# Two LoRA products of a macaron block move to another PSUM bank, and their chain is re-timed

## What was changed

The "z" product and the "weights" product (scores spread over the LoRA rows) of chunks 0 and 1 no longer go to banks 5 and 6 but to bank 7. The waits and helper functions that ordered them against the layer-norm transposes go away; in their place the two products join the list of users of bank 7, so each waits for the reader before it, and the next user waits for theirs. In the chain "last" the order becomes logits, scores, z, weights, back (z stood before scores). Chunk 0's chain begins in slot 82 in place of 83, chunk 1's and 2's in 99 and 115 as before. No arithmetic is added or removed.

```diff
-BASE = {"in": (-13, -12, 0, 11), "ssm": (20, 35, 51, 67), "last": (83, 99, 115)}
+BASE = {"in": (-13, -12, 0, 11), "ssm": (20, 35, 51, 67), "last": (82, 99, 115)}
 # PE
-  "last": {"t1": 0, "t2": 4, "logits": 6, "z": 9, "scores": 11, "weights": 13, "back": 17, "a_t1": 20, "a_t2": 24}},
+  "last": {"t1": 0, "t2": 4, "logits": 6, "scores": 10, "z": 12, "weights": 14, "back": 18, "a_t1": 20, "a_t2": 24}},
 # ACT
-  "last": {"rows": 3, "hi": 5, "exp": 8, "z_copy": 10, "out": 12, "zs_hi": 15, "a_rows": 23, "a_hi": 25}},
+  "last": {"rows": 3, "hi": 5, "exp": 8, "out": 11, "z_copy": 13, "zs_hi": 16, "a_rows": 23, "a_hi": 25}},
 # DVE
-  "last": {..., "zs": 14, "add": 18, "a_stats": 20, "a_lo": 25}},
+  "last": {..., "zs": 15, "add": 19, "a_stats": 20, "a_lo": 25}},
 # POOL
-  "last": {"norm": 1, "zs_lo": 16, "a_norm": 21},
+  "last": {"norm": 1, "zs_lo": 17, "a_norm": 21},
...
-        def z_bank(r, c):
-            return SIDE_T1 if r == 2 and c < QC else stage_bank(Z, r, c)
-        def weights_bank(r, c):
-            return SIDE_T2 if r == 2 and c < QC else stage_bank(EW, r, c)
...
             # norm_in
-                if in_loop(n, c) and z_before(t1_slot(n, c)):
-                    pe.wait_ge(s["z_copied"], z_before(t1_slot(n, c)))
             # norm_out
-                if in_loop(n, c) and weights_before(t2_slot(n, c)):
-                    pe.wait_ge(s["zs_ready"], weights_before(t2_slot(n, c)))
...
             # users of bank 7, in the order of their slots
-                          if at == slot and name in ("logits", "scores", "proj", "back")]]
+                          if at == slot and name in ("logits", "scores", "proj", "z", "weights", "back")]]
...
-            side_read = {"logits": "logit_step", "scores": "score_ready", "proj": "resid_ready", "back": "x_lora",
-                         "mix": "mix_read"}
+            side_read = {"logits": "logit_step", "scores": "score_ready", "proj": "resid_ready", "z": "z_copied",
+                         "weights": "zs_ready", "back": "x_lora", "mix": "mix_read"}
...
             # lora_z
-                    pe.wait_ge(s["normalized"], norms_before(t1_slot, last_slot("z", c)))
-                split_matmul(bank[:, z_bank(r, c), :], ...
+                    side_free("z", c)
+                split_matmul(bank[:, stage_bank(Z, r, c), :], ...
             # lora_weights
-                    before_n, before_c = NORMS[norms_before(t2_slot, last_slot("weights", c)) - 1]
-                    pe.wait_ge(s["xn_ready"], nth_hi(before_n, before_c))
+                    side_free("weights", c)
...
-                pe.matmul(bank[:, weights_bank(r, c), :], picks, ...
+                pe.matmul(bank[:, stage_bank(EW, r, c), :], picks, ...
```

More of the change, by code:

```diff
@@ L64 @@
            "ssm": {"t1": 0, "t2": 4, "proj": 10, "inner_t1": 11, "inner_t2": 15, "b_t1": 20, "b_t2": 24, "logits": 30, "scores": 36},
[1 row of a table removed]
[1 row of a table added]
     "act": {"in": {"take_in": 0, "rows": 3, "hi": 5, "exp": 8, "out": 12},
            "ssm": {"rows": 3, "copy": 5, "gelu": 8, "inner_rows": 14, "scale": 16, "b_rows": 23, "hi": 25, "exp": 32, "out": 37},
-           "last": {"rows": 3, "hi": 5, "exp": 8, "z_copy": 10, "out": 12, "zs_hi": 15, "a_rows": 23, "a_hi": 25}},
+           "last": {"rows": 3, "hi": 5, "exp": 8, "out": 11, "z_copy": 13, "zs_hi": 16, "a_rows": 23, "a_hi": 25}},
     "dve": {"in": {"stats": 0, "lo": 5, "pick": 6, "drop": 6, "total": 8, "share": 9},
            "ssm": {"stats": 0, "scan_in": 5, "scan": 6, "resid": 10, "inner_stats": 11, "b_stats": 20, "lo": 25, "pick": 30, "drop": 30, "total": 32, "share": 35},
-           "last": {"stats": 0, "lo": 5, "pick": 6, "drop": 6, "total": 8, "share": 9, "zs": 14, "add": 18, "a_stats": 20, "a_lo": 25}},
+           "last": {"stats": 0, "lo": 5, "pick": 6, "drop": 6, "total": 8, "share": 9, "zs": 15, "add": 19, "a_stats": 20, "a_lo": 25}},
     "pool": {"in": {"norm": 0},
            "ssm": {"norm": 0, "y": 7, "gelu_lo": 9, "inner_norm": 12, "add": 16, "b_norm": 21},
-           "last": {"norm": 1, "zs_lo": 16, "a_norm": 21}},
+           "last": {"norm": 1, "zs_lo": 17, "a_norm": 21}},
 }
@@ L181, in route_at @@
     return ROUTES.index((r, c))
[L184 to L215, removed]
 def picks_before(kr):
@@ L996, in lora_z @@
                     eng.wait_ge(s["zs_ready"], k - 1)
-                eng.activation(glu[:, k % 2, :], bank[:, z_bank(r, c), :], ACT.Copy).then_inc(s["z_copied"], 1)
+                eng.activation(glu[:, k % 2, :], bank[:, stage_bank(Z, r, c), :], ACT.Copy).then_inc(s["z_copied"], 1)
             def lora_hi(r, c):
@@ L1388, in lora_scaled @@
                     eng.wait_ge(s["gelu_lo_ready"], NC)
-                eng.tensor_tensor(z_weighted(r, c), glu[:, k % 2, :], bank[:, weights_bank(r, c), :], ALU.mult)\
+                eng.tensor_tensor(z_weighted(r, c), glu[:, k % 2, :], bank[:, stage_bank(EW, r, c), :], ALU.mult)\
                     .then_inc(s["zs_ready"], 1)
@@ L1865, in _ @@
                           for at, name in loop_steps("pe", chain, c)
-                          if at == slot and name in ("logits", "scores", "proj", "back")]]
+                          if at == slot and name in ("logits", "scores", "proj", "z", "weights", "back")]]
             side_uses = [(name[:3] if chain == "mix" else name,
-                          c if name in ("proj", "back") or chain == "mix" else
+                          c if name in ("proj", "z", "weights", "back") or chain == "mix" else
                           route_at(("in", "ssm", "last").index(chain), c)) for _, name, chain, c in side_uses]
-            side_read = {"logits": "logit_step", "scores": "score_ready", "proj": "resid_ready", "back": "x_lora",
-                         "mix": "mix_read"}
+            side_read = {"logits": "logit_step", "scores": "score_ready", "proj": "resid_ready", "z": "z_copied",
+                         "weights": "zs_ready", "back": "x_lora", "mix": "mix_read"}
             def side_free(name, i):
@@ L1948, in lora_z @@
                 if r == 2 and c < QC:
-                    pe.wait_ge(s["normalized"], norms_before(t1_slot, last_slot("z", c)))
-                split_matmul(bank[:, z_bank(r, c), :], sq_hi[:, 2, :], sq_lo[:, 2, :], xn_hi[:, at], xn_lo[:, at],
+                    side_free("z", c)
+                split_matmul(bank[:, stage_bank(Z, r, c), :], sq_hi[:, 2, :], sq_lo[:, 2, :], xn_hi[:, at], xn_lo[:, at],
                              True, True).then_inc(s["z_ready"], 1)
@@ L1957, in lora_weights @@
                 if r == 2 and c < QC:
-                    before_n, before_c = NORMS[norms_before(t2_slot, last_slot("weights", c)) - 1]
-                    pe.wait_ge(s["xn_ready"], nth_hi(before_n, before_c))
+                    side_free("weights", c)
                 pe.wait_ge(s["score_ready"], route_at(r, c) + 1)
                 picks = sel1[0:TRUE1].bitcast(F32) if r == 2 else sel1[:]
-                pe.matmul(bank[:, weights_bank(r, c), :], picks, score_rows_of(r, c), start=True, stop=True)\
+                pe.matmul(bank[:, stage_bank(EW, r, c), :], picks, score_rows_of(r, c), start=True, stop=True)\
                   .then_inc(s["ew_ready"], 1)
```

## What the kernel has to compute

```python
x = x + 0.5 * L0_ffn(ln(x))    # 16 experts, each token uses 4
x = x + L0_ssm(ln(x))          # scan along the tokens, gelu, projection, inner layer norm
x = x + 0.5 * L0_ffn(ln(x))    # the same 16 experts again
x = x + 0.5 * L1_ffn(ln(x))    # base product + 8 LoRA experts of rank 16, each token uses 2
x = x + L1_attn(ln(x))         # 16 heads, 1024 x 1024 scores per head
x = x + 0.5 * L1_ffn(ln(x))

def L1_ffn(x):
    probs = softmax(x @ gate_w.T)                 # 8 true and 2 null experts
    ew = normalised weights of the top 2          # "scores" in the kernel
    z = einsum('td,erd->ter', x, lora_A)          # "z"
    moe = einsum('ter,te,eor->to', z, ew, lora_B) * 2
    return x @ base_w.T + base_b + moe            # "back" adds both
```

## The kernel as it stood

| | |
|---|---|
| time, median of 3 runs | 738.83 us (737.87 to 740.13) |
| profiled execution, its own time | 740.13 us |
| its span in the profile | 738.3 us |
| PE busy | 657.8 us, 89% |
| ACT busy | 543.0 us, 74% |
| DVE busy | 491.6 us, 67% |
| POOL busy | 287.3 us, 39% |
| mean granted TensorE clock | 0.958 |

### Profiler output for the unedited kernel

One profiled execution on the slowest core, in us unless ns is written; L12 is line 12 of the kernel. 1 busy time (PEld: TensorE's weight loads), 2 busy tenths in 40 slices (PEclk: granted clock), 3 DMA queues, 4 the chain that ended last, 5 costly groups with the idle time before them and its releaser, 6 DMA issues.

```text
span 738.3 us, 11173 instructions
## 1 busy us (share of the span) xinstructions
PE 657.8 (89%) x3623; PEld 382.4 (52%) x3623; DVE 491.6 (67%) x1275; ACT 543.0 (74%) x745; POOL 287.3 (39%) x309
## 2 busy tenths in 40 slices
PE   3898999989998999999986599999999999999847
PEld 2576666667676777676755223343433333333334
DVE  4888988879899899898983334456542444544344
ACT  4766576668767777576572589999999999999722
POOL 3377466776757765554644310122310000000010
PEclk9999999999999999999997579999999999999966
DMA  9100333223322333232312995000059800000000
GB/s 233 57 1 32 114 106 96 91 83 100 98 101 93 100 100 97 86 101 95 98 39 72 189 196 164 1 1 1 1 105 192 162 1 1 1 1 15 15 3 29
DMA packets 31950, 56.64 MB, mean 77 GB/s; under 512 B 4704, under 2 KB 13376, under 8 KB 30384
## 3 DMA queue, kind: packets, MB, share of 16 engines
q1 hardware_dynamic: 30704, 55.48, 28.4%
q0 software_dynamic: 224, 0.34, 0.2%
q10 hardware_dynamic: 960, 0.07, 0.1%
HBM read 35.72 MB, written 3.38 MB: 53 GB/s over the span
## 4 chain that ended last, share of the span: by engine, by line
PE 45%; DVE 15%; issue 14%; POOL 13%; ACT 9%; DMA 1%; SPq 1%; ACTq 1%; DVEq 0%; POOLq 0%
PE bank L2087 15%; PE bank L2065 11%; POOL act_parts L782 8%; PE bank L1784 4%; ACT raw_w L1054 3%; PE bank L1786 3%; PE bank L1785 3%; DVE act L1338 3%; DVE bank L1327 2%; DVE up L1316 2%; POOL rstd L729 2%; DVE stats L1176 2%; PE bank L1932 1%; SPq L641 1%; PE bank L2095 1%
## 5 line engine op out<-in xcount | busy, mean ns | idle before, releaser
L1054 ACT ACTIVATE raw_w<-bank,minus_c 128x1024 f32<-128x1024 f32 x256 | 262.2, 1127 | 13.6 <-PE bank L2087 12.7
L782 POOL TENSOR_TENSOR act_parts<-act,act_parts 128x512 fp32r<-128x512 f32 x128 | 167.8, 1314 | 104.2 <-ACT act_parts L980 102.5
L980 ACT ACTIVATE act_parts<-act 128x512 fp32r<-128x512 f32 x128 | 80.7, 631 | 97.2 <-DVE act L1338 97.0
L1627 DVE TENSOR_TENSOR bank<-bank,fix 128x256 f32<-128x256 f32 x128 | 55.2, 432 | 140.5 <-PE bank L2065 140.4
L1784 PE MATMUL bank<-xn_parts,w_hi 128*128 128x512 f32 x256 | 109.0, 426 | 13.8 <-DVE up L1316 9.8
L1316 DVE TENSOR_SCALAR up<-bank,b_up 128x512 f32<-128x512 f32 x128 | 95.1, 743 | 24.2 <-PE bank L1786 22.1
L1786 PE MATMUL bank<-xn_parts,w_hi 128*128 128x512 f32 x256 | 101.2, 395 | 0.0
L1785 PE MATMUL bank<-xn_parts,w_lo 128*128 128x512 f32 x256 | 100.7, 393 | 0.0
L1338 DVE SCALAR_TENSOR_TENSOR act<-up,bank 128x512 f32<-128x512 f32 x128 | 86.5, 676 | 0.0
L726 POOL TENSOR_SCALAR var_eps<-mean_var 128x4 f32<-128x4 f32 x28 | 6.4, 228 | 199.6 <-DVE mean_var L1180 172.4
L966 ACT ACTIVATE bank<-bank,b_gate 128x512 f32<-128x512 f32 x112 | 73.1, 652 | 10.4 <-PE bank L1786 10.2
(11 more groups left out here) (242 smaller groups left out, 1053.8 us busy)
## 6 DMA issues: line engine op xcount, KB each, us to landing
grow<-scores SPq DMA_DIRECT2D x68, 256.0 KB, 3.2
early<-scores SPq DMA_DIRECT2D x44, 256.0 KB, 3.2
raw_w<-in_gate_up SPq DMA_DIRECT2D x4, 512.0 KB, 10.4
w_lo<-gelu_parts SPq DMA_DIRECT2D x8, 256.0 KB, 5.4
w_lo<-act_parts SPq DMA_DIRECT2D x8, 256.0 KB, 5.5
w_hi<-gelu_parts SPq DMA_DIRECT2D x6, 256.0 KB, 4.7
w_hi<-act_parts SPq DMA_DIRECT2D x6, 256.0 KB, 5.6
x_tok<-in_x SPq DMA_DIRECT2D x4, 256.0 KB, 4.3
```

The lines of the kernel that those rows point to most:

```text
L782: pool.tensor_tensor(act_lo[:, j % NACT, :], act[:, j % NACT, :], act_hi[:, j % NACT, :].bitcast(F32), ALU.subtract).then_inc(s["lo_ready" ...
L980: eng.activation(act_hi[:, j % NACT, :], act[:, j % NACT, :], ACT.Copy).then_inc(s["hi_ready"], 1)
L1054: eng.activation(probs[:, u % NP, :], pair, ACT.Exp, bias=minus_c[:, b:b + 1])\
```

## On the chip

The edit cost 1.2% of the run time.

The kernel after takes 747.58 us (median of 4 runs, 745.99 to 756.11) against 739.48 us (737.87 to 741.2) of the kernel before on the same chip: a ratio of 1.0124, interval 1.0083 to 1.0165. The ratio is taken over all executions on record, 21 of the kernel after with a median of 748.35 us, and so lies above the quotient of the two medians, 1.0110. The profiled execution took 750.84 us, its span is 749.0 us against 738.3 us.

What follows compares the result with a forecast made beforehand. TensorE and VectorE were both taken as nearly full in the expert loop, each holding the other when it falls behind. Three waits, 0.7 + 0.3 + 1.2 = 2.2 us, paid at the end, gave 741.0 us, range 738.8 to 744.3.

Steps and rivals of the forecast that it cites:

- The wait in slot 82: Chunk 0's first transpose, due at 259.18, waits for the residual VectorE finishes at 261.53; TensorE stands about 2.3 us.
- Its net cost is 0.7 us: Slot 82: layer-norm statistics on VectorE fall into the gap instead of after it, leaving 0.7 us net.
- A short wait for the logits in slot 88: Chunk 0's logits wait for ScalarE's copy of the ssm scores of slot 87; estimated net 0.3 us.
- The wait for bank 7 in slot 97: The ssm logits wait until VectorE has read the "weights" product: TensorE stands 2.4 us, net 1.2 us.
- These are all the waits that the change adds: Expert loop: the change adds three waits of TensorE, in slots 82, 88 and 97, net 2.2 us together.
- one slot behind its releaser in place of two: Reason given for all three waits: a bank 7 user or the first transpose now stands closer to its releaser.
- If nothing were absorbed it would be 5.3 us: Bound on the three TensorE waits of the expert loop at full length: 2.1 + 0.8 + 2.4 us.

## Looking back

### Why the prediction was wrong

Forecast were 2.2 us more than before, within 738.8 to 744.3 us; measured were 8.1 us more (747.58 against 739.48 us). The account below is of one profiled execution of each kernel, 750.84 against 740.13 us, in which the expert loop ended 10.3 us later (counted from its own start). "Lag" is how much later than in the kernel before a job of the loop runs.

**Main cause.** It is the start of chunk 0's chain one slot earlier, far more than the bank that z and weights moved to. With the start alone moved, the expert loop ended 8.4 us later and the kernel took 749.94 against 741.42 us; with the bank alone moved, the loop ended 1.3 us later. With both, it ended 10.3 us later. The run with the start alone moved has a stretch of half clock at 310 us that the kernel after does not have; without the 2.5 us gained around it, 5.9 us are left. The earlier start leaves several steps only zero or one slot behind what they wait for, in a loop in which neither TensorE nor VectorE has room, and puts a table switch of ScalarE ahead of the rows of another layer norm.

The sum of the 10.3 us. The first four parts are each from the kernel before with that part alone changed, the fifth from the kernel after with its two long waits filled:

| part | us of loop |
|---|---|
| first transpose in slot 82, before the residual is there | 2.0 |
| exponential with its table loads in slot 90, ahead of the rows of another norm (with one VectorE operation 1.1 us longer beside GpSimd) | 1.9 |
| wait for bank 7 ahead of the ssm logits in slot 97 | 1.3 |
| attention norm's first transpose in slot 102, in the slot of chunk 1's rows | 1.4 |
| TensorE at half clock twice (10.3 less 7.4 with the waits filled) | 2.9 |
| left over | 0.8 |

Point by point:

- *The wait in slot 82 is about 2.3 us long: right* (2.23 us). *Its net cost is 0.7 us because the layer-norm statistics fall into the gap and VectorE sets the pace afterwards: wrong in size.* With that transpose alone moved, and the statistics left where they were, the loop lost 2.03 us: VectorE had waited 0.3 us in 17 us before the change, and with TensorE stopped it had to wait 2.05 us for the next up product itself. Where the statistics moved into the gap and the clock stayed full (the start alone moved, and the kernel after with its waits filled), the loop lost 1.5 us by job 82. So the gap did absorb something, but about 0.5 us. In the kernel after VectorE stood 0.60 us ahead of the statistics and 1.68 us behind them, with the clock at half.
- *A short wait for the logits in slot 88, net 0.3 us: wrong.* No such wait is recorded. The term was put down without a row behind it; the 0.3 us that the lag does gain at slot 89 come with a wait of 0.52 us for VectorE.
- *The wait for bank 7 in slot 97 is 2.4 us long and costs 1.2 us net: right in mechanism and nearly in size.* It was 2.11 us, and cost 1.28 us with the bank alone moved. Here there was something to absorb it: in the kernel before TensorE waits 0.70 us for VectorE in the next slot, and with the bank alone moved that wait is gone.
- *These are all the waits that the change adds: the step that failed most.* Only users of bank 7 and the first transpose had been looked at. The start of the chain shifts most of its steps on all engines, and two of the others cost as much: the exponential (1.9 us) and the attention norm's transpose (1.4 us). The reason given, "one slot behind its releaser in place of two", does not fit the first transpose either: it went from one slot behind `add_out` to the same slot.
- *No term for the clock.* In the kernel after, behind each of the two long waits the granted clock was 0.50 for about 3 us. With both waits filled by useless products, as long as the waits, it stayed at 1.00 and the loop lost 7.4 us in place of 10.3. The Trainium skill, "TensorE: Matmul & The Clock Gate", section "What's actually happening", says that the clock gate is set by how busy TensorE has been recently and has just these two levels; the 0.50 and 1.00 of the windows agree.
- *If nothing were absorbed it would be 5.3 us:* even that bound lay below the 10.3 us of the loop, since it left out the same terms.

The left over 0.8 us is a balance, since the parts need not add. At full clock slot 82 costs 1.5 us and not 2.0 where the statistics move along; against that the lag gains 0.3 us at slot 89, 0.6 us more at slots 91 and 92 than the 1.9 us of the exponential, and 0.4 us behind slot 105. What the new order of the steps costs, which also brings chunk 1's scores one slot forward to slot 109, where TensorE waits 1.26 us for them, was not tried alone.

One mechanism in it shows in the rows. The transpose of the scores, which stands one slot behind `share` in place of two, waited 1.68 us in slot 92. Its releaser is a VectorE operation on 128x32 values that takes 0.18 us there in the kernel before and 1.29 us here. It started 0.02 us behind a GpSimd operation and ended just behind it, as the rows of the kernel after show:

```profile
293.81 1.26 POOL L740 TENSOR_TENSOR act_parts<-act,act_parts 128x512 fp32r<-128x512 f32 x1 [1.23 <-ACT act_parts L938]
293.83 1.29 DVE L1220 SCALAR_TENSOR_TENSOR share_hl<-picked,recip 128x32 f32<-128x32 f32 x1
...
295.17 0.60 PE L1812 MATMUL bank<-ident,share_hl 128*8 128x128 f32 x4 [1.68 <-DVE share_hl L1220]
```

By the Trainium skill, "SBUF — State Buffer", section "🔬 SBUF: two separate sides", VectorE and GpSimd share a port pair as an exclusive lock, held for the whole instruction; a VectorE operation with two SBUF inputs then waits for the GpSimd one to end. The two rows agree with it; no run isolates it. With the exponential alone moved the same stood in the same slot: there it was `picked`, 1.32 us in place of 0.19. So a part of this may be in the 1.9 us already.

Not settled is how the 5.9 us that the start alone cost at full clock divide over its steps, nor why the clock falls behind one wait and not behind another. And the whole times have intervals of about 0.3 to 0.7% to each side, so the shares stand on the timelines, not on them.

### What to carry to other kernels

When a chain beside a full loop is shifted by one slot, write down for every step on every engine what releases it and in which slot that stands; a shorter distance can be a wait of 1 to 2 us of TensorE (it was at slots 82, 97 and 102, and not at 88), and most of it is paid unless one of the two engines has idle time or movable work in that very stretch. Look also at what each step meets in its new slot on its own engine, table loads above all. And a wait of some 2 us in a kernel bound by TensorE may cost more than its length, as the clock can fall behind it.

### What the runs showed of the hardware

- A wait of 2.1 to 2.2 us does not always slow the clock. The granted clock fell to 0.50 after both such waits of the kernel after, but stayed at 1.00 after the same 2.11 us with the bank alone moved, and after the same 2.23 us with the first transpose alone moved. With the exponential alone moved it fell at about 310 us, where TensorE had waited no more than 0.70 us at a stretch in the 5 us before; the kernel before has the same wait of 0.70 us there, and no fall. The price of one fall in the changed stretch was 1.4 to 1.6 us at once: the lag grew 3.61 us at slot 97 in the kernel after and 2.25 us with the waits filled, and 3.96 against 2.41 us at slot 82. In the run with the waits filled, a fall at 72 us cost 0.8 us.
- A small VectorE operation that reads only SBUF can take a microsecond more when it starts just behind a GpSimd operation: it then ends 0.03 to 0.08 us behind that one. `share_hl` on 128x32 values takes 1.18 to 1.31 us in slots 109 and 125 of all eight kernels, and 0.18 us in slot 92 of the kernel before, where no GpSimd operation runs. One that reads a PSUM bank too (`logit<-logit,bank`, 128x64) started 0.02 us behind a GpSimd operation at 79.28 us of the kernel before and took its usual 0.22 us. In the run with the start alone moved, a 128x64 subtraction (`shifted`) took 1.25 us at 306.75 us, behind a GpSimd operation that started at 306.65. What a change of schedule moves is which operation is hit. The rows of the kernel before in slot 109:

```profile
334.40 1.28 POOL L782 TENSOR_TENSOR act_parts<-act,act_parts 128x512 fp32r<-128x512 f32 x1 [1.72 <-ACT act_parts L980]
...
334.53 1.20 DVE L1262 SCALAR_TENSOR_TENSOR share_hl<-picked,recip 128x32 f32<-128x32 f32 x1
```

- The loop repeats to 0.1 us from profile to profile where the code agrees (but for the one fall of the clock that cost 0.8 us), while the same instructions behind it spread over 6.7 us (347.7 to 354.4 us). Lags within a stretch told apart what whole times could not.
